# Attention chunks written out without an engine loop, score banks in rotation, queries read in place

## What was changed

The eight chunks of a batch are written out one after another on all engines, for the safe and the general version, with no engine loop inside the batch; what an engine decided by a register (first chunk or not) is decided when the program is built. TensorE counts tiles over the whole batch (0 to 255), and the pair of score banks is the count of steps modulo 3 throughout, so a step always takes the banks of three steps before; the two surplus score steps at the end of a batch, which started a chunk that does not exist, are gone. The scaled queries are written back into Q and read from there; QS and the DMAs that filled it are gone, and chunk c of the output goes to place c of Q. The load of the next batch's x no longer stands behind the loads of queries. TensorE waits for all of V ahead of the first scores. The diff, cut to its core (the general version and renamed slices left out):

```diff
@@ -45,8 +45,10 @@
 STEPS = 2 * T
-BUFFERS = 3
-SCORED = STEPS * NCH + 2
+SCORED = STEPS * NCH
+LEAD = 2
+HEADS = (range(LEAD), range(LEAD, H))
+PART = (slice(0, LEAD * CH), slice(LEAD * CH, H * CH))
 RING = 4
 HEAD = 8
@@ -65,19 +67,19 @@
 FREE0 = 2
 SUMMED = 4
 NORMALISED = 8
-QLOADS = (NCH + 1) * 16
 GEN = STEPS * (NCH + 1)
-def buffer(s):
-    return BUFFERS - 2 if s % STEPS == STEPS - 1 else s % STEPS % BUFFERS
-def freed_by(s):
-    return max(w for w in range(s) if buffer(w) == buffer(s))
+def bank(tile, h):
+    g = 2 * tile + h // 2
+    return g % 3 * 2 + h % 2
+def freed_by(tile, p):
+    return 2 * tile + p - 3
...
-        EA = sb("EA", [P, 2, 2, 2 * CH])
+        EA = sb("EA", [P, 2, H * CH])
         RM = sb("RM", [P, H, CH])
-        QS = sb("QS", [P, 2, CH])
...
+        def head_exps(jt, h):
+            columns = slice(h * CH, (h + 1) * CH)
+            return EA[:, jt // 4 % 2, columns] if aside(jt) else E[:, slot(jt), columns]
+        def scored(tile, p):
+            first = bank(tile, HEADS[p][0])
+            return BK8[:, first:first + len(HEADS[p]), :]
...
-            def queries(b):
-                def load_q(c):
-                    sp.dma_start(QS[:, c % 2, :], Q[:, bass.ts(c, CH)]).then_inc(s_q_in, 16)
-                sp.sem_inc(s_q_in, 16)
-                sp.wait_ge(s_qs, b * 2 + 2)
-                settle(sp)
-                load_q(1)
-                with sp.Fori(2, NCH) as c:
-                    sp.wait_ge(s_q_in, b * QLOADS + c * 16)
-                    sp.wait_ge(s_scores, b * SCORED + (c * STEPS - STEPS))
-                    load_q(c)
-                sp.wait_ge(s_q_in, b * QLOADS + NCH * 16)
-                sp.sem_inc(s_q_in, 16)
...
                 with pool.Else():
                     pool.sem_inc(s_gred, NCH + 1)
-                    with pool.Fori(0, NCH) as c:
+                    for c in range(NCH):
                         for k in range(1, ASIDE):
-                            if k == 4:
-                                with pool.If(c):
-                                    normalise(b * NCH + c, c)
+                            if k == 4 and c:
+                                normalise(c - 1)
                             accumulate(c, k)
-                normalise(b * NCH + NCH, 0)
+                normalise(NCH - 1)
...
-                def exponentials(c, first):
+                def exponentials(c):
                     for s in range(STEPS):
                         jt, p = s // 2, s % 2
-                        if s == 3 and first is None:
+                        if s == 3 and c:
                             copy_out(b * NCH + c)
-                        elif s == 3:
-                            with act.If(first):
-                                copy_out(b * NCH + c)
                         if p == 0:
                             chunk = b * NCH + c
@@ -537,12 +519,11 @@
                             else:
                                 act.wait_ge(s_adds, chunk * ADDS + (ADDS0 + adds_until(before)))
                         act.wait_ge(s_scores, b * SCORED + c * STEPS + (s + 1))
-                        nc.scalar.activation(exps(jt, p), S[buffer(s)].rearrange("p a n -> p (a n)"), ACT.Exp,
+                        nc.scalar.activation(exps(jt, p), scored(c * T + jt, p).rearrange("p a n -> p (a n)"), ACT.Exp,
                                              scale=SCALE0).then_inc(s_exp, 1)
-                with act.Fori(0, NCH // 2) as two:
-                    exponentials(two * 2, two)
-                    exponentials(two * 2 + 1, None)
+                for c in range(NCH):
+                    exponentials(c)
                 copy_out(b * NCH + NCH)
...
-                v.tensor_scalar(QS[:, 0, :], Q[:, first], SMALL[:, 9:10], None, ALU.mult).then_inc(s_qs, 1)
+                v.tensor_scalar(Q[:, first], Q[:, first], SMALL[:, 9:10], None, ALU.mult).then_inc(s_qs, 1)
...
                     dve.sem_inc(s_gadd, NCH * 2 * ASIDE)
-                    with dve.Fori(0, NCH // 2) as two:
-                        attend(two, 0, True)
-                        attend(two, 1, True)
+                    for c in range(NCH):
+                        attend(c, True)
...
-                def scores(s, par, safe):
-                    jt, p = s // 2, s % 2
-                    for i in range(2):
-                        h = 2 * p + i
-                        last = mm(S[buffer(s)][:, i, :], K[D * h:D * h + D, jt * P:(jt + 1) * P],
-                                  QS[D * h:D * h + D, par, :], stop=safe)
+                def scores(tile, p, safe):
+                    c, jt = tile // T, tile % T
+                    for h in HEADS[p]:
+                        rows = slice(D * h, D * h + D)
+                        last = mm(BK[bank(tile, h)], K[rows, jt * P:(jt + 1) * P], Q[rows, c * CH:(c + 1) * CH], stop=safe)
                     if not safe:
-                        for i in range(2):
-                            last = mm(S[buffer(s)][:, i, :], NEG, RM[:, 2 * p + i, :], start=False)
-                    return last
...
-                def attend(two, par, safe):
-                    c = two * 2 + par
-                    chunk = b * NCH + c
-                    for jt in range(T):
-                        for s in (2 * jt + 2, 2 * jt + 3):
-                            if s > 2:
-                                pe.wait_ge(s_exp, chunk * STEPS + freed_by(s) + 1)
-                            if s == STEPS:
-                                pe.wait_ge(s_q_in, b * QLOADS + (c + 2) * 16)
-                                if not safe:
-                                    pe.wait_ge(s_exp, chunk * STEPS + STEPS)
-                                    maxima(1 - par, b * GEN + c * STEPS + STEPS, b * (NCH + 1) + c + 2)
-                            scores(s % STEPS, par if s < STEPS else 1 - par, safe).then_inc(s_scores, 1)
-                        if jt:
-                            valued(chunk, jt - 1)
-                        elif par:
-                            valued(chunk - 1, T - 1)
-                        else:
-                            with pe.If(two):
-                                valued(chunk - 1, T - 1)
-                        if jt == SUMMED:
-                            if par:
-                                sums(chunk, 0)
-                            else:
-                                with pe.If(two):
-                                    sums(chunk, 1)
-                def valued(chunk, jt):
+                def valued(tile):
+                    c, jt = tile // T, tile % T
                     if jt == 0:
-                        pe.wait_ge(s_pvc, chunk + 1)
-                    pe.wait_ge(s_exp, chunk * STEPS + (2 * jt + 2))
+                        pe.wait_ge(s_pvc, b * NCH + c + 1)
+                    pe.wait_ge(s_exp, b * (STEPS * NCH) + (2 * tile + 2))
                     values(jt)
                 def attention(safe):
                     pe.wait_ge(s_qs, b * 2 + 1)
-                    pe.wait_ge(s_v, b * NCH + 4)
-                    if not safe:
-                        maxima(0, b * GEN, b * (NCH + 1) + 1)
-                    for s in range(2):
-                        scores(s, 0, safe).then_inc(s_scores, 1)
                     pe.wait_ge(s_v, b * NCH + NCH)
-                    settle(pe)
-                    with pe.Fori(0, NCH // 2) as two:
-                        attend(two, 0, safe)
-                        attend(two, 1, safe)
-                    valued(b * NCH + NCH - 1, T - 1)
+                    for tile in range(NCH * T):
+                        c, jt = tile // T, tile % T
+                        if tile == T:
+                            pe.wait_ge(s_qs, b * 2 + 2)
+                        if jt == 0 and not safe:
+                            if c:
+                                pe.wait_ge(s_exp, b * (STEPS * NCH) + c * STEPS)
+                            maxima(c)
+                        for p in range(2):
+                            if freed_by(tile, p) >= 0:
+                                pe.wait_ge(s_exp, b * (STEPS * NCH) + (freed_by(tile, p) + 1))
+                            scores(tile, p, safe)
+                        if tile > 1:
+                            valued(tile - 2)
+                        if c and jt == SUMMED + 1:
+                            sums(b * NCH + c, (c + 1) % 2)
+                    valued(NCH * T - 2)
+                    valued(NCH * T - 1)
                 settle(pe)
                 general = pe.value_load(FLAG[0:1, 0:1], min_val=0, max_val=1)
                 with pe.If(general):
                     attention(False)
+                    pe.sem_inc(s_gscore, STEPS)
                 with pe.Else():
```

More of the change, by code:

```diff
@@ L134, in hybrid_kernel @@
         KE = sb("KE", [P, 2 * N])
-        EA = sb("EA", [P, 2, 2, 2 * CH])
+        EA = sb("EA", [P, 2, H * CH])
         RM = sb("RM", [P, H, CH])
-        QS = sb("QS", [P, 2, CH])
         XN = sb("XN", [P, T, C])
         Z = sb("Z", [P, N])
```

(145 more changed lines are left out.)

10 lines of the change are left out of this document (5 added, 5 removed).

## The computation

```python
# layer 0, x normalised by groups beforehand
qkv = jnp.einsum('bxyc,cf->bxyf', x, w_qkv)
q, k, v = (to_seq(t) for t in jnp.split(qkv, 3, axis=-1))   # (B, 4096, 4, 32)
q = l2norm_axis1(q)
k = l2norm_axis1(k)
sim = jnp.einsum('bihd,bjhd->bhij', q, k) * 10.0
attn = jax.nn.softmax(sim, axis=-1)
out = jnp.einsum('bhij,bjhd->bhid', attn, v)
out = jnp.einsum('bxyd,dc->bxyc', out.transpose(0, 2, 1, 3).reshape(B, H, W, dim), w_out) + b_out
x = x + out
# layer 1
t = t + attention1(_ln_t(t))
t = t + experts(_ln_t(t))
```

## The kernel as it stood

| | |
|---|---|
| time, median of 3 (lowest to highest) | 3294.57 us (3291.92 to 3295.43) |
| profiled execution's own time | 3286.95 us |
| its span in the profile | 3285.1 us |
| mean granted TensorE clock | 0.956 |
| TensorE busy | 3053.2 us (93%) |
| VectorE busy | 2550.4 us (78%) |
| ScalarE busy | 2425.9 us (74%) |
| GpSimd busy | 688.8 us (21%) |
| share of TensorE's matmul line (L1043) in the chain that ended last | 80% |
| scores: MATMUL BK<-QS,K | 8224 records, 1325.0 us busy |
| values: MATMUL BK<-KE,V and BK<-EA,V | 6144 and 2048 records, 829.5 and 272.7 us busy |
| exponentials: ACTIVATE KE<-BK and EA<-BK | 1536 and 512, 1491.4 and 499.7 us busy |
| loads of queries: DMA QS<-Q | 28, 256 KB each, 4.3 us to landing |

### Profiler output for the unedited kernel

The page is one execution under the profiler, slowest core; times in us unless marked ns, Lnnn a source line. Parts: engine busy times, 40 slices in busy tenths (PEclk is TensorE's granted clock), DMA queues, the critical chain, the costliest instruction groups (busy, mean ns, idle before and its releaser), DMA issues.

```text
span 3285.1 us, 62787 instructions
## 1 busy us (share of the span) xinstructions
PE 3053.2 (93%) x20400; PEld 1135.5 (35%) x20400; DVE 2550.4 (78%) x3652; ACT 2425.9 (74%) x3168; POOL 688.8 (21%) x726
## 2 busy tenths in 40 slices
PE   6999999979899999998989999999888999999988
PEld 3222222375422222237532222223743222222374
DVE  5878787878687878787868787778786878778877
ACT  5888888744688888874468888887446888888644
POOL 1112121114211111111421111111152212111115
PEclk8999999988899999998989999999898999999989
DMA  2555556400155555540015565554002555545400
GB/s 64 111 103 106 107 108 131 91 1 20 38 107 101 113 101 114 118 91 1 20 43 110 98 115 100 116 109 90 1 20 50 109 104 107 109 95 99 83 1 26
DMA packets 76197, 265.31 MB, mean 81 GB/s; under 512 B 8608, under 2 KB 10688, under 8 KB 75840
## 3 DMA queue, kind: packets, MB, share of 16 engines
q0 software_dynamic: 64512, 234.91, 37.9%
q1 hardware_dynamic: 11328, 25.85, 2.1%
HBM read 10.12 MB, written 8.39 MB: 6 GB/s over the span
## 4 chain that ended last, share of the span: by engine, by line
PE 81%; issue 10%; DVE 5%; DMA 1%; POOL 1%; ACT 0%; SPq 0%; DVEq 0%; POOLq 0%; ACTq 0%
PE BK L1043 80%; DVE X L1016 2%; PE BK L1048 1%; DMA RM<-EA 1%; POOL KE L463 1%; DVE ST L688 0%; DVE ST L649 0%; DVE X L1008 0%; SPq L322 0%; DVE RU L643 0%; DVE RU L642 0%; DMA XN<-in_x 0%; DVE X L853 0%; POOL Q L403 0%; ACT XT L559 0%
## 5 line engine op out<-in xcount | busy, mean ns | idle before, releaser
L823 DVE TENSOR_TENSOR XT<-XT,KE 128x1024 f32<-128x1024 f32 x1344 | 1547.3, 1218 | 257.8 <-ACT KE L540 257.6
L540 ACT ACTIVATE KE<-BK 128x1024 f32<-128x1024 f32 x1536 | 1491.4, 1022 | 282.8 <-PE BK L1043 194.0
L1043 PE MATMUL BK<-QS,K 32*128 32x512 f32 x8224 | 1325.0, 651 | 59.0 <-issue 59.0
L1043 PE MATMUL BK<-KE,V 128*32 128x512 f32 x6144 | 829.5, 613 | 0.0
L1043 PEld LDWEIGHTS BK<-QS,K 32*128 32x128 f32 x8224 | 429.9, 185 | 960.4 <-issue 514.0
L422 POOL DMA_DIRECT2D RM<-EA x448 | 391.7, 925 | 1705.4 <-ACT EA L540 1499.2
L540 ACT ACTIVATE EA<-BK 128x1024 f32<-128x1024 f32 x512 | 499.7, 1021 | 56.8 <-PE BK L1043 31.1
L1043 PEld LDWEIGHTS BK<-KE,V 128*32 128x32 f32 x6144 | 122.0, 108 | 595.8 <-ACT KE L540 352.7
L1043 PE MATMUL BK<-EA,V 128*32 128x512 f32 x2048 | 272.7, 605 | 0.0
L797 DVE TENSOR_TENSOR XT<-KE 128x1024 f32<-128x1024 f32 x64 | 75.5, 1222 | 253.1 <-ACT KE L540 253.1
L1043 PE MATMUL BK<-WEXP,XT 128*128 128x512 f32 x512 | 236.0, 607 | 15.3 <-DVE X L1016 15.3
(11 more groups left out here) (153 smaller groups left out, 1850.0 us busy)
## 6 DMA issues: line engine op xcount, KB each, us to landing
RM<-EA POOLq DMA_DIRECT2D x448, 512.0 KB, 6.1
XN<-in_x SPq DMA_DIRECT2D x16, 512.0 KB, 6.4
out<-X SPq DMA_DIRECT2D x16, 512.0 KB, 2.6
QS<-Q SPq DMA_DIRECT2D x28, 256.0 KB, 4.3
WEXP<-in_L_ffn_expert_w SPq DMA_DIRECT2D x1, 512.0 KB, 6.5
CONST<-in_consts SPq DMA_DIRECT2D x1, 384.0 KB, 6.1
WQKV<-in_L_conv_w_qkv SPq DMA_DIRECT2D x1, 192.0 KB, 2.4
WQKV<-in_L_attn_W_qkv SPq DMA_DIRECT2D x1, 192.0 KB, 6.3
```

The source lines that it names most:

```text
L540: nc.scalar.activation(exps(jt, p), S[buffer(s)].rearrange("p a n -> p (a n)"), ACT.Exp, scale=SCALE0).then_inc(s_exp, 1)
L823: v.tensor_tensor(acc, acc, exps(jt, p), ALU.add).then_inc(s_adds, 1)
L1043: return nc.tensor.matmul(o, lhsT, rhs, start=start, stop=stop, skip_group_check=shared)
```

## Expected

TensorE was taken to bound attention. Buffers 32, jumps 64 and surplus steps 4, less 4 given back, made 96 us: 3294.6 - 96 = 3198 us, 8 times in 10 between 3182 and 3225.

## On the chip

Change in run time: -3.3%.

The kernel after takes 3189.15 us (median of 4 executions, 3182.14 to 3189.97), the kernel before 3295.0 us in the same comparison (3291.92 to 3301.73): a ratio of 0.9671, with a 95% interval of 0.9651 to 0.9692. That is 106 us less; the forecast was 3198 us, 96 us less.

The account below looks back on a forecast made before the run.

Parts of the forecast that it names:

- TensorE sets the pace in attention: Inside attention: TensorE busy all 60.00 of an undisturbed 60 us, ScalarE 53.12, VectorE 52.49, so TensorE's stops cost in full.
- Jumps: Engine loop's jump back after every second chunk: some 5.3 us each, 3 in each of 4 batches, 64 us saved.
- Score buffers: Each chunk's end: step 63 reuses step 61's buffer and waits about 1.0 us, 8 times in 4 batches; 32 us saved.
- Surplus steps: Two surplus score steps per batch fall away: 1.1 us each batch, 4 us saved.
- The loads of queries off the DMA queue: Loads of queries leave the DMA queue; listed among the smaller effects, with no size of its own.
- 4 us given back: First scores wait for all of V, perhaps 1 us a batch lost; early x load may delay some transfers 1 or 2.
- The way to a slower time: Each of 8 chunks pays a jump's cost on first pass: 170 us instead of 64, 3368 us; slower given 0.04.

## Review

### Why the prediction was right, and by how much its terms were off

The main cause of the measured outcome is that the engine loop's jump back, at the end of every second chunk, is gone. With the loops alone removed the kernel took 3224.4 us, 71 of the 106 us; with TensorE's loop alone kept it took 3286.6, and with that loop at one jump a batch instead of three 3248.8; the kernel before took 3295.0 and the kernel after 3189.2. The second cause is the score buffers: with the old assignment alone put back into the new kernel a batch's attention lasted 570.3 us instead of 563.0, 29 us over the four batches (22 by the median times).

- **TensorE sets the pace in attention, so what stops it is paid in full: right.** All other work stayed, and every chunk went down to the same 70.10 us, with ScalarE busy 53 of 60 us.
- **Jumps, forecast as 12 x 5.3 = 64 us: right mechanism, a term sized too small.** From first scores to last copy the loops cost 5.8 us a turn, 70 us in all (5.9 a turn in the second batch), and the run without loops gained 71. The estimate took the distance of four group starts at one turn; what the fallen clock still costs behind them (a granted clock of 0.84 from 357.7 to 360.1 us in the trace of before) and the longer period of the chunk that follows some turns (71.6 instead of 71.03 us) were left out. It was read at one turn whose gap was 3.84 us; the twelve gaps are 3.55 to 4.29.
- **Score buffers, a step that waits at each chunk's end for a buffer used two steps before, forecast as 32 x 1.0 = 32 us: right, slightly too large.** The group is 1.07 us shorter, but 0.16 us come back as a longer wait at the output copy (1.67 us instead of 1.51), and the gain is 0.93 us in most chunks and 0.7 in the last: 29 us.
- **Surplus steps (two score steps a batch), forecast as 1.1 us a batch, 4 us: about right, but not measured alone.** The kernel with only the loops removed and the kernel after with only the old buffers put back differ in the surplus steps, the in-place queries and the start of attention: 1.4 us a batch between first scores and last copy, 5.6 us. No run parts these.
- **The loads of queries off the DMA queue: forecast without a price.** With the loops gone and the old score buffers in place, the periods were 71.03 us with the double buffer QS and its DMAs, the same as without them (71.02 to 71.04). Reading in place gave nothing inside a chunk.
- **4 us given back for waiting on all of V and for the early load of x: wrong, nothing was given back.** The first scores came 41.65, 40.22, 40.27 and 40.35 us after the batch's first transpose, against 41.88, 40.82, 40.84 and 41.00 before. And no chunk of any batch shows a delayed accumulation: all periods are 70.10 us, though the load now lies at the start of attention.
- **The way to a slower time, a stop at each chunk's first pass through new code, priced at 3368 us: it did not happen.** Written out, with nothing else changed, every period but the last was 71.03 us. What costs is to leave the sequence, not to meet code for the first time.

The terms as measured make 69.6 + 28.8 + 5.6 = 104 us inside attention, against 96 forecast in all and 106 measured by the medians. They are differences along one chain of kernels from before to after, so that they add up is no proof of any of them. Against the forecast the jumps are 6 us more, the surplus steps and what came with them 2 more, the 4 given back are missing, and the buffers are 3 less: the errors partly cancel.

Why a jump back stops an engine for 4 us is not shown by an experiment of its own, but the traces bear on it. They have the packets of the DMA queues that bring instructions: on q8 they are of 16384 bytes, on q14 of 8192. With TensorE's loop alone kept, exactly one packet of q8 starts within each of the loop's 12 gaps, 0.9 to 2.0 us after TensorE fell idle, and the next matmul follows 2.4 to 2.6 us behind the packet's start. The gap of 4.09 us from 350.48 to 354.57 us has one such packet. The whole span's count of q8 for the kernel before, for TensorE's loop at one jump a batch, and for the kernel after (packets, MB, share):

```profile
q8 instruction: 198, 3.24, 0.4%
...
q8 instruction: 190, 3.11, 0.4%
...
q8 instruction: 182, 2.98, 0.4%
```

With the loops gone q8 has 182 packets too, with TensorE's loop alone 198, and with ScalarE's alone 182. So the queue brings more blocks where TensorE jumps more often: 16 for 12 jumps, 8 for 4. The stop of 3.10 to 3.28 us that is left at each batch's first scores has one such packet in it too, 0.3 to 0.6 us after its start, and there the code passed over lies ahead. A fetch thus goes with the stops in either direction; what passes between its landing (a packet takes about 1 us) and the next matmul is open.

The Trainium skill, page "Runtime: NRT & Kernel Launch", section on instruction fetch mechanics, states that code is fetched ahead in sequence in blocks of 16 KiB, and that a taken branch to code outside the window held makes the engine wait for a fetch. The runs agree as far as they reach: inside the chunks straight code never stopped TensorE, branches whose body was run, or passed over where it is short, cost nothing, a jump back over 64 key tiles or over 128 cost the same (4.09 and 4.17 us idle), and the blocks are of 16384 bytes on q8; those of 8192 on q14 differ from it, and there the measurement decides. The Trainium skill, page "Advanced Engine Details and Errata", section on control flow timing, gives about 51 ns for an unconditional branch and 108 ns for a conditional one; the 3.84 us that TensorE stood idle at a turn of the kernel before are far more than both together, so the executing of the branch is not the cost.

### What to carry to other kernels

Look for idle time put down to "issue" that returns once a turn, on any engine that feeds the critical one: here each jump back was worth 5.8 us, about a third of it at the lower clock behind the gap, and going through more of the loop in each turn cuts the number of jumps (on TensorE, with the other engines written out, one jump a batch instead of three left 24 us of the loss). Removing it on one of two coupled engines is not worth half: inside attention TensorE's loop alone kept all of the 70 us, ScalarE's alone 53 (by the medians of the whole time 62 and 54 of 71). And where buffers rotate, let the rotation run on over the chunks; a rotation whose length does not divide the chunk's steps, started anew at each chunk, leaves one short distance at each end, to be seen as one group that is longer than its neighbours while the engine counts as busy.

### What the runs showed of the hardware that was not expected

The granted clock fell behind gaps of TensorE far shorter than those of its own loop. With ScalarE's loop alone it was 1.00 in a gap of 2.14 us (349.0 to 351.1 us), 0.94 in the next 2.2 us, in which TensorE had only 13 matmul records, and 0.55 in the 3.5 us after, near the lower of the two levels. The fall shows only after the work has begun again, in matmul groups of 2.09 and 1.59 us. Of this run's 12 turns, eight with gaps of 1.89 to 2.29 us had such a fall and four with gaps of 1.21 to 1.87 us had none; whether the gap alone decides it, or the sparse work behind it too, the run does not show.

A stop of TensorE for 3.0 to 3.8 us, with an instruction fetch in it, stands ahead of the first scores of each batch in every kernel of this case: a jump forward over much code appears to cost nearly as much as a jump back. The load of the flag into a register stands at the same place, and no run parts the two.

The stretch from a batch's last output copy to its first expert matmul takes one of two lengths: 110.5 to 112.3 us or 114.3 to 115.3 us, for instance 111.99 and then 115.15, 115.22 and 114.94 us in the four batches of the kernel written out but for TensorE's forward branches, and only the shorter one in before and after. Nothing in it was edited; the cause is open, and it moves a single execution by up to 10 us.
